# Eleven graph stages over one 4096x4096 matrix, walked as triangles of 512x512 blocks with the row sums kept in SBUF

### What is the reference?

```python
for _ in range(3):                      # the last "vu" is not needed: v is returned
    v = mlp(adj @ u, uv_weights)        # three layers of 128x128, leaky relu after each
    u = mlp(adj @ v, vu_weights)
x = layernorm(x + v)
x = layernorm(x + relu(inv_deg * (alpha * adj @ x + (1 - alpha) * x) @ W.T + b))
x = layernorm(x + x @ Wself.T + (adj @ x) @ Wneigh.T + b)
h = relu(adj @ (f1 * (adj @ (x @ W1))))
x = layernorm(x + adj @ (f2 * (adj @ (h @ W2))))
```

### Which lines change?

A 512x512 block of adjT becomes the unit of storage, loading and multiplying. In sweep s, a block ends a row of stage s and begins a row of stage s+1; each product is twelve matmuls into one of five PSUM banks, and VectorE adds the bank, times the undone scale of that chunk of x, to a row sum in SBUF (y_part). The order of the rows turns round from stage to stage, and a program lays the blocks out over 14 slots in SBUF ahead of time. x has one scale per chunk and two sets of parts, for even and odd stages. The first sweep scales adj in place in f32, transposes in f32 (one transpose where there were two), takes heads (ScalarE) and tails (VectorE) from PSUM, and also does 34 of the 64 blocks of stage 1: 21 as 48 matmuls of 128 columns a block, 13 whole. Bias and leaky relu of a layer become one activation. The loops are written out. New core, cut:

```diff
+def triangle(s):
+    def ends(p, cs):
+        return [(s, p, c) for c in cs]
+    def begins(p):
+        return [(s + 1, p, c) for c in range(p + 1)] if s < LAST else []
+    def woven(p):
+        a, b = ends(p, range(p)), begins(p - 3 if p < 7 else p - 1)
+        if p == 6:
+            b = begins(4)
+        return [v for n in range(max(len(a), len(b))) for v in a[n:n + 1] + b[n:n + 1]]
+    order = []
+    if s == 1:
+        order += [(1, 7 - 7, 1)]
+    order += ends(2, [1]) + ends(3, [1, 2])
+    if s == 1:
+        order += ends(4, [1, 2, 3])
+    order += ends(0, [0]) + ends(1, [0]) + ends(2, [0]) + ends(3, [0])
+    order += ends(4, [0] if s == 1 else range(4))
+    if s == 1:
+        order += ends(5, [0, 1])
+    if s == 1:
+        a, b = ends(5, [2, 3, 4]), begins(2)
+        order += begins(0) + begins(1) + [v for n in range(3) for v in (a[n], b[n])]
+    elif s == LAST:
+        order += ends(5, range(5))
+    elif STAGES[s] in NORM:
+        a, b = ends(5, range(5)), [v for p in range(3) for v in begins(p)]
+        late = STAGES[s] == "uv_norm"
+        order += a[:late] + b[:1] + a[late:1] + b[1:2] + a[1:2 + late] + b[2:4] + a[2 + late:3] + b[4:5] + a[3:4] + b[5:] + a[4:]
+    else:
+        order += begins(0) + begins(1) + woven(5)
+    order += begins(3) + woven(6) + begins(5) + woven(7)
+    if s < LAST:
+        order += begins(7)[:-1]
+    return order
...
+def first_sweep():
+    fills = []
+    for t in range(TILES):
+        i, j = divmod(t, ROWS)
+        if j == 0 and i >= 2:
+            fills.append(("held", i - 1, i - 2))
+        if j == 3 and i >= 1:
+            fills.append(("held", i - 1, i - 1))
+        for c in range(0, i - 1, REGIONS):
+            fills.append(("regions", t, range(c, min(c + REGIONS, i - 1))))
+    return fills
...
+def starts():
+    end = {}
+    for n, v in enumerate(PRODUCTS):
+        if v.s == v.sweep:
+            end[v.s, place_of(v.s, v.i)] = n
+    at = [None] * (CHUNKS - 1) + [-1]
+    for s in range(1, LAST + 1):
+        for p in range(CHUNKS):
+            apart = 4 if STAGES[s] in NORM and s < LAST else 3
+            at.append(max(end[s, p], at[-1] + apart))
+    return at
...
+            def load_block(n):
+                (sweep, i, c), b, given_up = LOADS[n]
+                if given_up >= 0:
+                    sp.wait_ge(s_fill, N0 + given_up + 1)
+                    if n in HELD_LAST:
+                        wait_held_stored(b)
+                elif b < ASM_SLOT:
+                    t = {0: TILES - 2, 1: TILES - 1, 2: TILES - 3}[b // 2]
+                    sp.wait_ge(s_turned, CHUNKS * (t + 1))
+                elif b < HOLD_SLOT:
+                    sp.wait_ge(s_mult, CHUNKS * TILES)
+                    for r in range((b - ASM_SLOT) * ROWS, (b - ASM_SLOT + 1) * ROWS):
+                        sp.wait_ge(s_stored[r], 16 * ((len(PIECES) - r + RING - 1) // RING))
+                else:
+                    sp.wait_ge(s_fill, FILLS.index(("held", 6, 5 if b == HOLD_SLOT else 6)) + 1)
+                    wait_held_stored(b)
...
+            def heads(t, q):
+                i, j = divmod(t, ROWS)
+                act.wait_ge(s_turned, CHUNKS * t + q + 1)
+                if in_hold(i, q):
+                    before = held_before(i, q)
+                    if before and j == 0:
+                        act.wait_ge(s_hstored[hold_slot(i, q) - HOLD_SLOT], 16 * ROWS * before)
+                        act.wait_ge(s_fill, FILLS.index(("held", i - 2, q - 2)) + 1)
+                elif PIECES[t, q] >= RING:
+                    act.wait_ge(s_stored[ring_place(t, q)], 16 * (PIECES[t, q] // RING))
+                    act.wait_ge(s_mult, before_in_ring(t, q))
+                nc.scalar.activation(piece(t, q)[:, :, 0, :], tiles3(turned[(CHUNKS * t + q) % TURNED][:, :]),
+                                     ACT.Copy).then_inc(s_head, 1)
...
+            def tails(t, q):
+                dve.wait_ge(s_head, CHUNKS * t + q + 1)
+                to = piece(t, q)
+                nc.vector.tensor_tensor(to[:, :, 1, :], tiles3(turned[(CHUNKS * t + q) % TURNED][:, :]), to[:, :, 0, :],
+                                        ALU.subtract).then_inc(s_tail, 1)
...
+            def add_whole(n, src, s, i, c, first):
+                dve.wait_ge(s_fill, n + 1)
+                if first:
+                    nc.vector.tensor_scalar(y_part[:, i, :], src, x_undo[:, s % 2, c:c + 1], None,
+                                            ALU.mult).then_inc(s_evict, 1)
+                else:
+                    dve.wait_ge(s_evict, evictions(n))
+                    nc.vector.scalar_tensor_tensor(y_part[:, i, :], src, x_undo[:, s % 2, c:c + 1], y_part[:, i, :],
+                                                   ALU.mult, ALU.add).then_inc(s_evict, 1)
...
+            for n in range(NPROD + STEPS):
+                if n < NPROD:
+                    v = PRODUCTS[n]
+                    add_whole(N0 + n, acc[n % ACCS][:, :], v.s, v.i, v.c, v.first)
+                for f, at in finishing(n):
+                    kind = kind_of(f)
+                    if at == 0:
+                        z_of(f)
...
+            def add_up(s, k, to, head, tail, start, stop):
+                nc.tensor.matmul(to, x_parts[:, s % 2, k, 0, :], head, start=start, stop=False)
+                nc.tensor.matmul(to, x_parts[:, s % 2, k, 0, :], tail, start=False, stop=False)
+                return nc.tensor.matmul(to, x_parts[:, s % 2, k, 1, :], head, start=False, stop=stop)
+            def transpose(t, q):
+                g = CHUNKS * t + q
+                if q % 2 == 0:
+                    pe.wait_ge(*parts_scaled(t, q // 2))
+                if g >= TURNED:
+                    pe.wait_ge(s_tail, g - TURNED + 1)
+                for k in range(ROWS):
+                    last = nc.tensor.transpose(turned[g % TURNED][:, k * P:(k + 1) * P],
+                                               nat[t % NATS][:, q * CHUNK + k * P:q * CHUNK + (k + 1) * P], ident[:, :])
+                last.then_inc(s_turned, 1)
+            def multiply(t, q):
+                i, j = divmod(t, ROWS)
+                src = piece(t, q)
+                for k in range(ROWS):
+                    last = add_up(0, ROWS * q + k, acc0[:, j * P:(j + 1) * P], src[:, k, 0, :], src[:, k, 1, :],
+                                  q == 0 and k == 0, q == CHUNKS - 1 and k == ROWS - 1)
+                last.then_inc(s_mult, 1)
+            def region(t, q):
+                i, j = divmod(t, ROWS)
+                c0 = q - q % REGIONS
+                n = FILLS.index(("regions", t, range(c0, min(c0 + REGIONS, i - 1))))
+                if q == c0 and n >= 2:
+                    pe.wait_ge(s_evict, evictions(n - 1))
+                src, r = piece(t, q), q - c0
+                for k in range(ROWS):
+                    last = add_up(1, ROWS * q + k, gathered[n % 2][:, r * P:(r + 1) * P], src[:, k, 0, :], src[:, k, 1, :],
+                                  k == 0, k == ROWS - 1)
+                if q == min(c0 + REGIONS, i - 1) - 1:
+                    last.then_inc(s_fill, 1)
+            def whole(s, c, where, to):
+                for k in range(ROWS):
+                    last = add_up(s, ROWS * c + k, tiles3(to), where[:, :, k, 0, :], where[:, :, k, 1, :],
+                                  k == 0, k == ROWS - 1)
+                last.then_inc(s_fill, 1)
+            def held(i, c):
+                n = FILLS.index(("held", i, c))
+                pe.wait_ge(s_xtail, parts_made(1, c))
+                if n >= 2:
+                    pe.wait_ge(s_evict, evictions(n - 1))
+                whole(1, c, slot[hold_slot(i, c)], gathered[n % 2][:, :])
+            def product(n):
+                v = PRODUCTS[n]
+                if v.load is not None:
+                    pe.wait_ge(s_slot[v.slot], 16 * v.load)
+                pe.wait_ge(s_xtail, parts_made(v.s, v.c))
+                if n >= ACCS:
+                    pe.wait_ge(s_evict, evictions(N0 + n - ACCS + 1))
+                elif n == 3:
+                    pe.wait_ge(s_z, CHUNKS)
+                elif n == 4:
+                    pe.wait_ge(s_evict, evictions(N0))
+                whole(v.s, v.c, slot[v.slot], acc[n % ACCS][:, :])
...
+            for t in range(TILES):
+                i, j = divmod(t, ROWS)
+                for q in range(CHUNKS):
+                    g = CHUNKS * t + q
+                    if g + LEAD < CHUNKS * TILES:
+                        transpose((g + LEAD) // CHUNKS, (g + LEAD) % CHUNKS)
+                    if t == 0:
+                        pe.wait_ge(s_xtail, q + 1)
+                    if (j, q) == (0, 0) and i >= 2:
+                        held(i - 1, i - 2)
+                    if (j, q) == (3, 0) and i >= 1:
+                        held(i - 1, i - 1)
+                    if (j, q) == (3, 2):
+                        pe.wait_ge(s_diag, ROWS * (i + 1))
+                        if i:
+                            pe.wait_ge(s_h2, i)
```

(282 more changed lines are left out.)

1002 lines of the change are left out of this document (399 added, 603 removed).

### Where does the old version spend its time?

The page is one execution under the profiler, slowest core; times in us unless marked ns, Lnnn a source line. Parts: engine busy times, 40 slices in busy tenths (PEclk is TensorE's granted clock), DMA queues, the critical chain, the costliest instruction groups (busy, mean ns, idle before and its releaser), DMA issues.

```text
span 2323.2 us, 39084 instructions
## 1 busy us (share of the span) xinstructions
PE 2170.7 (93%) x13856; PEld 1163.8 (50%) x13856; DVE 849.2 (37%) x1701; ACT 541.7 (23%) x903; POOL 32.9 (1%) x62
## 2 busy tenths in 40 slices
PE   5888888999999999999999999999999999999997
PEld 4777777544444444444444444444444444444443
DVE  6898989521312222133343343223112112112212
ACT  7888888300100110022220011001001001001000
POOL 0000000000000000000000000000000000000000
PEclk9999999999999999999999999999999999999999
DMA  8988899878777776787777777777878778787986
GB/s 282 318 301 298 298 308 310 283 268 308 265 276 274 256 285 253 271 289 282 276 270 271 294 280 289 264 302 265 302 274 310 285 290 306 275 308 277 345 300 233
DMA packets 201761, 664.46 MB, mean 286 GB/s; under 512 B 16880, under 2 KB 100208, under 8 KB 201712
## 3 DMA queue, kind: packets, MB, share of 16 engines
q1 hardware_dynamic: 199152, 655.39, 78.2%
q0 software_dynamic: 2560, 8.39, 1.0%
HBM read 602.90 MB, written 60.82 MB: 286 GB/s over the span
## 4 chain that ended last, share of the span: by engine, by line
PE 62%; DMA 28%; DVE 4%; issue 3%; ACT 1%; SPq 0%; DVEq 0%; POOL 0%; ACTq 0%; POOLq 0%
DMA region<-adjT 22%; PE acc_early L901 16%; PE acc_early L902 15%; PE acc_early L903 15%; DMA region<-adj 5%; PE acc_late L901 3%; PE acc_late L903 3%; PE acc_late L902 3%; DVE region L647 2%; PE m L918 1%; DVE region L312 1%; PE m L927 1%; PE m L923 1%; PE turned L976 1%; PE turned L977 1%
## 5 line engine op out<-in xcount | busy, mean ns | idle before, releaser
L901 PE MATMUL acc_early<-region,x_parts 128*128 128x512 f16 (+2 forms) x2576 | 834.5, 335 | 57.4 <-DMA region<-adjT 41.3
L902 PE MATMUL acc_early<-region,x_parts 128*128 128x512 f16 (+2 forms) x2576 | 832.4, 334 | 0.0
L903 PE MATMUL acc_early<-region,x_parts 128*128 128x512 f16 (+2 forms) x2576 | 832.2, 334 | 0.0
L901 PEld LDWEIGHTS acc_early<-region,x_parts 128*128 128x128 f16 x2576 | 252.6, 98 | 322.9 <-DMA region<-adjT 99.1
L656 DVE SCALAR_TENSOR_TENSOR z<-acc_late,x_undo,early 128x512 f32<-128x512 f32 x88 | 66.1, 751 | 917.1 <-PE acc_late L903 917.1
L903 PEld LDWEIGHTS acc_early<-region,x_parts 128*128 128x128 f16 x2576 | 252.8, 98 | 217.2
L902 PEld LDWEIGHTS acc_early<-region,x_parts 128*128 128x128 f16 x2576 | 253.0, 98 | 204.4 <-issue 10.9
L514 ACT ACTIVATE early<-acc_early,x_undo 128x512 f32<-128x512 f32 x88 | 60.1, 683 | 934.5 <-PE acc_early L903 934.4
L901 PE MATMUL acc_early<-home,x_parts 128*128 (+2 forms) x560 | 187.2, 338 | 17.4 <-ACT home L508 14.0
L902 PE MATMUL acc_early<-home,x_parts 128*128 (+2 forms) x560 | 187.4, 338 | 0.0
L903 PE MATMUL acc_early<-home,x_parts 128*128 (+2 forms) x560 | 186.9, 337 | 0.0
(11 more groups left out here) (100 smaller groups left out, 1476.9 us busy)
## 6 DMA issues: line engine op xcount, KB each, us to landing
region<-adjT SPq DMA_DIRECT2D x640, 768.0 KB, 6.3
region<-adj SPq DMA_DIRECT2D x128, 512.0 KB, 5.8
adjT<-region SPq DMA_DIRECT2D x64, 576.0 KB, 6.7
region<-adjT SPq DMA_DIRECT2D x80, 256.0 KB, 6.4
adjT<-region SPq DMA_DIRECT2D x32, 384.0 KB, 6.3
adjT<-region SPq DMA_DIRECT2D x32, 192.0 KB, 4.7
region<-adjT SPq DMA_DIRECT2D x8, 512.0 KB, 6.9
x_f<-x POOLq DMA_DIRECT2D x16, 256.0 KB, 5.3
```

The costliest lines, as they stand in the source:

```text
L901: nc.tensor.matmul(to, x_parts[:, k, 0, :], head, start=first, stop=False)
L902: nc.tensor.matmul(to, x_parts[:, k, 0, :], tail, start=False, stop=False)
L903: return nc.tensor.matmul(to, x_parts[:, k, 1, :], head, start=False, stop=last)
```

### How fast was the old version?

| what | value |
|---|---|
| median of three runs | 2327.34 us |
| profiled execution, span | 2323.2 us |
| mean granted TensorE clock | 0.995 |
| PE, DVE, ACT busy | 2170.7, 849.2, 541.7 us |
| moved by DMA | 664.46 MB, 286 GB/s |
| z<-acc_late on DVE, 128x512 f32 (L656) | 751 ns |
| early<-acc_early on ACT, 128x512 f32 (L514) | 683 ns |
| magnitudes on ACT, 128x1024 (L484), without accumulator read | 1053 ns |

### Did it help?

Run time went down by 4.7%.

The changed kernel takes 2,218.9 us (2,217.7 to 2,220.4, four runs) against 2,326.8 us before on the same chip: a ratio of 0.9534, 95% interval 0.9521 to 0.9548. The forecast was 2,250 us. The profiled execution has a span of 2,217.4 us against 2,323.2, 105.8 us less, at a granted clock of 0.999 (before 0.995).

The account below looks back on a forecast made before the run. The prediction took TensorE to set the time almost everywhere: first stage 505 us plus later stages 1,741 us is 2,246 us, and 4 us outside the span give 2,250 us, between 2,185 and 2,320 us.

Parts of the forecast that it names:

- Each loaded block serves two stages, so the waits for loads should nearly go.: Later stages: sharing each block between two stages should nearly end matmul waits for adjT loads, 41.3 + 19.4 us.
- little more than half as often: Later stages: how often adjT would be read compared with before, as each loaded block serves two stages.
- The waits 41.3 + 19.4 us: Later stages: profile-row waits of matmuls for adjT loads, taken off as 61 us.
- The first stage at 505 us, from about 450.: First stage: gains about 100 us of short matmuls and whole blocks; waits shrink but stay; ends at 505 us, before near 450.
- over 400 us: First stage: ScalarE's total for 256 evictions, 128 magnitude passes with accumulator reads, and some scaling.
- The prices in a full stream that were worked out from two shapes, 211 and 53 ns: TensorE: 512 columns cost about 211 ns and 128 about 53 ns, from records of 380 and 222 ns.
- Later stages at 1,741 us.: Stages after the first: 1,873 - 86 (moved blocks) - 61 (load waits) + 15 (new waits and stage ends) = 1,741 us.
- The 1,873 us from which it started: Later stages: rough time after the first stage before the change, 1,620 us of it in 640 blocks.
- the 15 us allowed for new waits: Later stages: allowance for new waits and stage ends, with VectorE's SBUF sums at about 0.75 us a block.
- The slower case, one chain through three banks at 2.5 us a piece.: First stage: transposing, head, tail and multiplying run as one chain; 256 pieces take 640 us, kernel 2,385 us; slower given 0.14.

### Why was the prediction right in its total, and where its reasons failed?

**Main cause.** The sum of TensorE's matmuls hardly changed; its waiting fell, in two places. First, TensorE no longer waits for loads in the later stages, because a load is now issued long enough before its block is needed. Counted from the starts of the matmuls (from one start to the next, less the 0.2155 us of a full stream), the waits for loads cost 83.6 us before and nothing after; loading only a third of each streamed buffer in nine stages took 78 us off the kernel before. And when the changed kernel was made to issue each load only two products (5.2 us) ahead, with as many bytes as before, it lost 53 us again, from 2,218.9 to 2,272.0. Second, 34 blocks of stage 1, 88 us of a later stage's time, were put into the first stage, where TensorE stood idle for 78 us, by the rows nearly all of it waiting for ScalarE and VectorE; that stage grew by only 43.2 us, from 429.8 to 473.0 us, with an idle time of 54 us. Against this stand the new waits of the small layers, 24.1 us by the rows and 28.9 by the starts. The later stages together fell by 149.0 us: 88 for the moved blocks, and 61 for fewer waits, the new ones taken off; 149.0 - 43.2 = 105.8 us is the gain in the spans.

How much of the second part is the move alone is shown only within bounds. The first stage was rebuilt at the same time: ScalarE waited in it 56.1 us for loads of adj before and 3.7 us after, and the granted clock was 0.98 before and 1.00 after; no run tells the worth of these. With three quarters of the moved matmuls left out, 67 of 90 us, the stage is 39 us shorter. So, a few us of the clock aside, all of them cost there between 39 and 61 us, and their move is worth between 27 and 49 us.

**"Each loaded block serves two stages, so the waits for loads should nearly go."** The waits went, the reason was wrong. This is the step that failed. Loading a block anew for 62 in 100 of its second uses, which brings back the bytes of before, gave 2,218.2 us, and loading for every product, 780 MB in place of 508, gave 2,217.0 us: sharing blocks between two stages is worth nothing in time when the loads are issued this early. Nor is adjT read "little more than half as often": its loads are 360 MB in place of 528, two thirds, since a part of adjT stayed in SBUF before. What sets the waits is the time from issue to landing against the TensorE work that lies between the issue and the need, the lead. Before, a buffer is reloaded when its three tiles are used up. For the last four of the eight loads of a chunk three other buffers remain: 27 matmuls x 0.2155 = 5.8 us, and now and then a small layer. For the first four the eight tiles that are not streamed come in between too, 51 matmuls or 11.0 us. A landing takes (source view of the loads in the kernel before):

```profile
L383 SPq DMA_DIRECT2D region<-adjT x640: 340/346/1033, 427.4 to 2303.4; - x160
...
  PE acc_early L901: 41.3, 76
  PE acc_late L901: 19.4, 32
...
DMA to landing us min/median/max: 4.0/6.3/9.3
```

6.3 us in the median against 5.8 us: of the half of the loads with the short lead many come late by a little, and in the trace every wait falls on the sixth, seventh or eighth load of a chunk. In the changed kernel, by its own plan of the slots, a slot comes free 2 to 19 products before its next block is needed, 12 in the median, which is 31 us; there is no such wait. I had not compared the landing with the lead, though both stand in the trace. By the Trainium skill ("DMA: Bandwidth & Descriptors", "Anatomy of one DMA — SWDGE (gpsimd) path") a single DMA takes about 2.0 us and its bytes at 436 GB/s, an estimate of 4.4 us for 1.05 MB and 3.8 us for 0.79 MB. The shortest landings here, 4.6 and 4.0 us, lie close to it, though SyncE issued these loads and not GpSimd.

**"The waits 41.3 + 19.4 us" as the worth of the loads.** Too small: it was 83.6 us by the starts, and in nine of ten stages the thin loads were worth 78 us. A row counts a wait from the modelled end of the matmul before, and that end is late: 0.38 us after a start, where the next matmul of a full stream starts after 0.215 us. So each of the 108 waits hides up to 0.165 us, 18 us in all, and waits shorter than that show no row. The Trainium skill ("Perfetto Trace Analysis", "Summary: the profiler window per engine type") says that the end of a TensorE record is an estimate. Starts every 0.215 us under records of 0.38 us agree with it.

**The first stage at 505 us, from about 450.** Right in kind, 32 us too long: it runs to 473.0 us, from 429.8. The boundary of before was set 20 us late, by a window's edge and not by the last short product, and that also made the later stages too short before. The growth was put at 55 us and is 43.2. ScalarE was put at over 400 us there and is busy 342. What was argued for it held: with 67 us of matmuls taken out of it again it became only 39 us shorter, so more than TensorE's own work sets its length, and 1,024 f32 transposes at 0.11 us cost as much as 2,048 in f16 at 0.055. The prices in a full stream that were worked out from two shapes, 211 and 53 ns, came out at 215.5 and 55.5.

**Later stages at 1,741 us.** They take 1,744.4. The agreement is luck. The 1,873 us from which it started were 20 too few, the waits for loads were worth 84 us where 61 were taken off, and the 15 us allowed for new waits were 24.1 by the rows and 28.9 by the starts; these errors nearly cancel. So the 31 us by which the total was too high are nearly all the first stage's.

**The slower case, one chain through three banks at 2.5 us a piece.** It did not happen: 256 pieces in 473 us are 1.85 us each, the 34 blocks included.

### What carries over to other kernels?

For a stream of loads, set the time from issue to landing beside the compute that lies between the issue and the need, before counting bytes: 6.3 us against 5.8 us, for half of the loads, cost this kernel some 80 us, while at a long lead 273 MB more cost nothing. Work moved into a stretch where its engine waits for others can cost less there than its own time, here 39 of 67 us. Place a stage's boundary by its last instruction, not by a window's edge.

### What was not expected of the hardware?

One core drew 392 GB/s over 300 us, at a DMA share of 0.99, with TensorE never idle. Over that whole run, at 352 GB/s, loads of 1 MB landed in 6.8 us in the median, against 4.8 us in the changed kernel with 209 GB/s in its later stages. A wait shown by the records of TensorE is smaller than what it costs, here by up to 0.165 us for each wait behind a matmul of 512 columns: 60.7 us of rows were 83.6 us.
